# Second-layer expert weights fetched two experts at a time

**Trace summary.** How to read it: one execution, slowest core, us unless ns; L and a number is a source line. 1 busy time by engine, 2 the same in 40 slices (tenths; PEclk the granted TensorE clock), 3 DMA queues, 4 the chain that set the end, 5 groups by cost and what they waited for, 6 DMA issues and landing times.

```text
span 1168.4 us, 14359 instructions; the slowest of 8 cores (1151.5 to 1168.4 us)
## 1 busy us (share of the span) xinstructions
PE 913.2 (78%) x4528; PEld 420.7 (36%) x4528; DVE 823.7 (71%) x748; ACT 346.3 (30%) x884; POOL 25.4 (2%) x51
## 2 busy tenths in 40 slices
PE   4899999999566667999998989966574738565675
PEld 2455544444333333444443434422221313222232
DVE  6365269999999998666666656656575757566775
ACT  3567646666356654333331330000000000000000
POOL 1112000000000000000000000000000000000000
PEclk9999999999899998999999989987688868788898
DMA  9999959899798879999999999999999999999996
GB/s 235 206 334 260 251 164 317 268 338 296 261 342 311 267 256 309 330 312 328 317 328 304 299 289 317 318 303 321 300 313 324 315 317 317 321 322 313 340 320 229
DMA packets 82617, 347.93 MB, mean 298 GB/s; under 512 B 9184, under 2 KB 9568, under 8 KB 64112
## 3 DMA queue, kind: packets, MB, share of 16 engines
q1 hardware_dynamic: 66560, 312.41, 81.5%
q0 software_dynamic: 6768, 17.83, 7.9%
q10 hardware_dynamic: 9216, 16.78, 4.4%
HBM read 349.08 MB, written 8.39 MB: 306 GB/s over the span
## 4 chain that ended last, share of the span: by engine, by line
DMA 52%; DVE 25%; PE 15%; issue 6%; DVEq 1%; SPq 0%; POOL 0%; ACT 0%; ACTq 0%; POOLq 0%
DMA ring<-s 28%; DMA baseB<-s 16%; DVE baseA L338 9%; PE ps L701 9%; DVE baseB L317 5%; PE ps L727 5%; DVE baseA L317 4%; DMA wq_s<-s 3%; DMA qy<-gw 2%; DVE small L432 2%; DMA wk_s<-s 1%; DMA baseB<-s2t 1%; PE ps L622 1%; DVE wq_s L452 1%; DVE kh L371 1%
## 5 line engine op out<-in xcount | busy, mean ns | idle before, releaser
L338 DVE SCALAR_TENSOR_TENSOR baseA<-ring,small,baseA 128x1024 f32<-128x1024 f32 (+1 forms) x102 | 129.4, 1269 | 72.9 <-DMA ring<-s 69.6
L338 DVE SCALAR_TENSOR_TENSOR baseA<-baseB,small,baseA 128x1024 f32<-128x1024 f32 (+1 forms) x96 | 119.0, 1240 | 66.9 <-DMA baseB<-s 57.6
L317 DVE SCALAR_TENSOR_TENSOR baseB<-ring,small,baseB 128x2048 f32<-128x2048 f32 x44 | 103.3, 2349 | 27.5 <-DMA ring<-s 26.4
L317 DVE SCALAR_TENSOR_TENSOR baseA<-ring,small,baseA 128x2048 f32<-128x2048 f32 x42 | 98.7, 2350 | 26.4 <-DMA ring<-s 24.3
L639 PE MATMUL ps<-wv_s,xn 128*128 128x512 bf16 (+1 forms) x304 | 74.3, 389 | 8.3 <-ACT wq_s L569 8.1
L564 ACT ACTIVATE wq_s<-ps,small 112x128 bf16<-112x128 f32 (+1 forms) x152 | 53.1, 361 | 70.1 <-DVE small L432 70.1
L775 PE MATMUL ps<-xn,gm 128*128 128x512 bf16 x320 | 71.2, 387 | 0.6 <-ACT qy L575 0.6
L701 PE MATMUL ps<-xn,qy 128*128 128x512 bf16 x256 | 61.7, 394 | 4.9 <-DMA qy<-gw 3.6
L791 PE MATMUL ps<-xn,wq_s 128*128 128x512 bf16 x256 | 57.6, 387 | 5.1 <-ACT xn L591 2.8
L727 PE MATMUL ps<-xn,wq_s 128*128 128x512 bf16 x256 | 61.5, 387 | 0.0
L359 DVE TENSOR_SCALAR kh<-kh,small 128x1024 bf16<-128x1024 f32 (+1 forms) x33 | 26.9, 815 | 46.9 <-ACT small L478 46.9
(11 more groups left out here) (146 smaller groups left out, 1344.9 us busy)
## 6 DMA issues: line engine op xcount, KB each, us to landing
ring<-s SPq DMA_DIRECT2D x94, 1024.0 KB, 7.7
ring<-s SPq DMA_DIRECT2D x108, 512.0 KB, 7.9
baseB<-s SPq DMA_DIRECT2D x106, 512.0 KB, 7.6
wq_s<-s SPq DMA_DIRECT2D x34, 512.0 KB, 8.1
kh<-x SPq DMA_DIRECT2D x32, 512.0 KB, 11.1
baseA<-s SPq DMA_DIRECT2D x31, 512.0 KB, 7.4
kh<-s SPq DMA_DIRECT2D x11, 1024.0 KB, 10.6
wq_s<-s SPq DMA_DIRECT2D x8, 1024.0 KB, 10.4
```

The source lines that it names most:

```text
L317: v.scalar_tensor_tensor(dst, block1(n), s(S_G + e), base1[p % 2], op0=ALU.mult, op1=ALU.add).then_inc(S["v_merge"], 1)
L338: v.scalar_tensor_tensor(dst[:, 0:cols], ring2[SLOT2[n]][:, at:at + cols], s(S_G + e), base2[g % 2][:, 0:cols], op0=ALU.mult, op1=ALU.add) ...
```

**Starting point.**

| | before |
|---|---|
| median of 3 | 1170.81 us (1170.73 to 1176.58) |
| profiled execution | 1169.96 us, span 1168.4 us (core 1, the slowest; the cores 1151.5 to 1168.4) |
| TensorE busy | 913.2 us, 78% |
| VectorE busy | 823.7 us, 71% |
| ScalarE busy | 346.3 us, 30% |
| DMA, mean over the span | 347.93 MB, 298 GB/s |
| chain that ended last | DMA 52%, VectorE 25%, TensorE 15% |

**Computes.**

```python
xn = _layernorm(x)
x = x + attention(xn) + ffn(xn)        # attention: window of 16, 8 heads, RMS-normed q and k
# ffn, for every batch row b:
h = relu(x @ gate_w1.T + gate_b1)
g = (h @ gate_w2.T + gate_b2).mean(axis=1)             # one weight per expert, 8 experts
mW1 = W1 + einsum('be,efh->bfh', g, TW1);  mb1 = b1 + g @ Tb1
mW2 = W2 + einsum('be,ehf->bhf', g, TW2);  mb2 = b2 + g @ Tb2
u = gelu(x @ mW1.T + mb1)
out = u @ mW2.T + mb2
```

**Modification.** The expert blocks of the second layer come in pairs: one transfer brings two experts (1 MB, 8 KB a row) into one place. There are two such places up to the 32nd transfer (the end of the eighth group) and three from then on, the third in what held the fifth small place and the two wo places. wo gets one place, in what was the seventh merged place, so seven merged places stay; wo is loaded after 24 of the first layer's blocks, and then whenever the last one has been multiplied. Merges still take one expert each.

```diff
-    ring2 = [R[0][:, 0:2048].bitcast(F32), R[0][:, 2048:4096].bitcast(F32),
-             A[1][:, 0:2048].bitcast(F32), A[1][:, 2048:4096].bitcast(F32),
-             WQ[:, 4096:6144].bitcast(F32)]
+    ring2 = [R[0].bitcast(F32), A[1].bitcast(F32), WQ[:, 4096:8192].bitcast(F32)]
     m2 = ([R[1][:, i * 1024:(i + 1) * 1024] for i in range(4)] + [cb[:, 256 + i * 1024:1280 + i * 1024] for i in range(2)]
-          + [WV[:, 6144:7168], WV[:, 7168:8192]])
-    NM2 = 8
+          + [WV[:, 7168:8192]])
+    NM2 = 7
...
-    FIVE = 80
+    NG2 = 33
+    THIRD = 32
 
     def slot2(n):
-        return n % 4 if n < FIVE else (n - FIVE + 4) % 5
-
-    SLOT2 = [slot2(n) for n in range(256)]
+        return n % 2 if n < THIRD else (n - THIRD + 2) % 3
+
+    SLOT2 = [slot2(n) for n in range(4 * NG2)]
...
     def merged2(n):
-        return n + 1 if n < 248 else 248 + 2 * (n - 247)
-    wo = [WQ[:, 6144:7168], WQ[:, 7168:8192]]
+        return 2 * (n + 1)
+
+    wo = WV[:, 6144:7168]
...
-            for e in range(8):
-                n = 8 * g + e
-                if n < 2:
+            for e in range(0, 8, 2):
+                n = 4 * g + e // 2
+                if n == 0:
                     q.wait_ge(S["v_merge"], 126)
-                elif n < 4:
+                elif n == 1:
                     q.wait_ge(S["v_merge"], 128)
-                elif n == FIVE:
+                elif n == THIRD:
                     q.wait_ge(S["t_f1"], 28)
                 else:
                     q.wait_ge(S["v_merge"], 128 + merged2(before2(n)))
-                q.dma_start(out=ring2[SLOT2[n]], in_=s2_d[g, :, 1 + e]).then_inc(S["d_s2%d" % SLOT2[n]], 16)
+                q.dma_start(out=ring2[SLOT2[n]].rearrange("p (e c) -> p e c", c=1024), in_=s2_d[g, :, 1 + e:3 + e]
+                            ).then_inc(S["d_s2%d" % SLOT2[n]], 16)
...
-            if ht < 2:
-                q.wait_ge(S["t_f1"], 28)
+            if ht == 0:
+                q.wait_ge(S["t_f1"], 24)
             else:
-                q.wait_ge(S["t_fin"], ht - 1)
-            q.dma_start(out=wo[ht % 2], in_=wo_d[ht]).then_inc(S["d_wo%d" % (ht % 2)], 16)
+                q.wait_ge(S["t_wo"], ht)
+            q.dma_start(out=wo, in_=wo_d[ht]).then_inc(S["d_wo"], 16)
...
-        n = m if g < 31 else 248 + (m - 248) // 2
+        n = m // 2
         cols = 1024 if g < 31 else 512
-        at = 0 if g < 31 else 512 * (e % 2)
+        at = cols * (e % 2)
```

More of the change, by code:

```diff
@@ L171, in build_program @@
              + ["d_pbase0", "d_pbase1"] + ["d_pblk%d" % i for i in (0, 1, 2, 7, 8)]
-             + ["d_b20", "d_b21"] + ["d_s2%d" % i for i in range(5)]
-             + ["d_xr%d" % i for i in range(4)] + ["d_st%d" % i for i in range(4)] + ["d_wo0", "d_wo1"]
+             + ["d_b20", "d_b21"] + ["d_s2%d" % i for i in range(3)]
+             + ["d_xr%d" % i for i in range(4)] + ["d_st%d" % i for i in range(4)] + ["d_wo"]
              + ["v_st", "v_ag", "v_xn", "v_hb", "v_pr", "v_gr", "v_g", "v_mb", "v_merge", "v_kh", "v_khs",
@@ L178, in build_program @@
                 "t_tr", "t_gate", "t_g", "t_proj", "t_kh", "t_ssqh", "t_ssq", "t_v", "t_s", "t_pt", "t_y",
-                "t_f1", "t_f2", "t_fin"])
+                "t_f1", "t_f2", "t_wo", "t_fin"])
     S = {n: stack.enter_context(nc.semaphore(n)) for n in names}
@@ L256, in sync_prog @@
             for e in range(0, 8, 2):
-                n = 248 + 4 * (g - 31) + e // 2
+                n = 4 * g + e // 2
                 q.wait_ge(S["v_merge"], 128 + merged2(before2(n)))
-                q.dma_start(out=ring2[SLOT2[n]].rearrange("p (e c) -> p e c", c=512), in_=st_d[g - 31][:, 1 + e:3 + e]
+                q.dma_start(out=ring2[SLOT2[n]][:, 0:1024].rearrange("p (e c) -> p e c", c=512), in_=st_d[g - 31][:, 1 + e:3 + e]
                             ).then_inc(S["d_s2%d" % SLOT2[n]], 16)
@@ L333, in merge2 @@
                 v.wait_ge(S["t_s"], NU)
-            if g in (6, 7):
+            if g == 6:
                 v.wait_ge(S["t_f1"], 24)
@@ L812, in tensor_prog @@
                     if qt == 0:
-                        t_.wait_ge(S["d_wo%d" % (ht % 2)], 16 * (ht // 2 + 1))
+                        t_.wait_ge(S["d_wo"], 16 * (ht + 1))
                         for k in range(8):
                             for ch in range(4):
-                                t_.matmul(banks[ch], wo[ht % 2][:, k * 128:(k + 1) * 128],
-                                          qy3[:, k, 512 * ch: 512 * (ch + 1)], start=False, stop=False)
+                                mm = t_.matmul(banks[ch], wo[:, k * 128:(k + 1) * 128],
+                                               qy3[:, k, 512 * ch: 512 * (ch + 1)], start=False, stop=False)
+                        mm.then_inc(S["t_wo"], 1)
                     if qt == 3:
```

**Predicted.** The prediction took the weight stream to bound the kernel from 623 us on. It summed 1171 + 6 (two places starving the stream) - 2.5 (longer rows) to about 1174 us, range 1158 to 1188.

**Outcome.** The edit cost 1.8% of the run time.

The kernel became slower: 1193.8 us median (1190.08 to 1198.52) against 1171.81 us (1170.73 to 1176.58) in the same comparison, a ratio of 1.0178 with a 95% interval of 1.0139 to 1.0217. The profiled execution took 1193.82 us; its slowest core, core 3, had a span of 1192.2 us, 23.8 us more than core 1 before.

The account below looks back on a forecast made before the run.

Parts of the forecast that it names:

- What bounds the kernel: From 623 us to the end, the weight stream binds; bytes, merges and matmuls stay the same, so only its rate counts.
- The two-place stretch can lose: Some eight groups of 4.72 MB: 17.0 us a group against 15.4, 13 us in all, of which 6 us were taken.
- the 15.4: Two-place stretch: the time in us a group takes at the 307 GB/s of the kernel before.
- The gain of 2.5 us from 8 KB rows: Over the 400 us with three places: 1 MB transfers run at 320 GB/s against 318, giving back about 2.5 us.
- The larger hope of 327 GB/s: If 8 KB rows reach DMA share 0.99, 327 GB/s take some 11 us off, about 1160 us; chance of faster 0.27.
- Three places lose nothing: With three places a transfer may take 11.1 us at 318 GB/s, so no loss is expected there.
- seven merged places and one wo place are enough: The eighth merged place and second wo place are not missed, as TensorE keeps up with the merges.
- The way to slower: Two places starve the stream in full and the last, half-filled places do too: 1186 us; chance of slower 0.33.

**Why the prediction was wrong.**

The prediction gave 1174 us: a loss of 6 us where only two places serve the stream, and a gain of 2.5 us from longer rows later. The kernel took 1193.8 us.

The main cause of the measured outcome: for the first eight groups of the second layer the same 2 MB of memory were two places of 1 MB instead of four of 512 KB. A place is free again only when its whole megabyte has landed and both experts in it have been merged, and meanwhile the stream ran dry again and again (on core 3 no byte moved from 646.0 to 649.25 us). It fell from 307 to 258 GB/s between 640 and 740 us, and the eight groups took 149.6 us instead of 128.1. With four small places put back for these groups alone, and all else of the change kept, the ratio to the kernel before was 1.0015 (0.9983 to 1.0047), where the change has 1.0178 (1.0210 in a second comparison).

- **What bounds the kernel.** The prediction said that from 623 us on only the rate of the weight stream moves the end. Right: TensorE and VectorE did the same work, and 21.5 of 25.4 us of the mean span are the starved stretch.
- **The two-place stretch can lose.** The mechanism was right, and the step that failed is the size of this term: 6 us stood in the sum and 21.5 were measured. The prediction estimated a turn of 8.5 us for a place (landing 5.7, two merges 2.6, issue 0.2), a loss of 13 us in eight groups, and then said that "landing can be quicker with less in flight; I take half, 6 us". Landing was not quicker. A megabyte took 6.3 to 6.5 us in the median with two places between 640 and 740 us, and the two merges 2.67 us. The measured turn was 149.6 / 16 = 9.35 us, 0.85 more than estimated: 13.6 us in sixteen turns. The kernel before took 128.1 us for these groups and not 8 x 15.4 = 123.2, which takes 4.9 us off: the 307 GB/s behind the 15.4 count every transfer, and only 28.81 of the 30.73 MB in that stretch were these weights. 13 + 13.6 - 4.9 = 21.7 us, where 6 stood in the sum.
- **Why half could not be taken.** The 5.7 us was built on 4.1 us, the earliest landing of a 512 KB load, and was halved in its effect because that load had "other transfers under way". It had next to none but its own pair. SyncE's queue on core 1 before, and the DMA view of 619 to 629 us in slices of 0.25 us:

```profile
615.37 1.02 SPq L252 DMA_DIRECT2D ring<-s  x2
623.28 0.80 SPq L252 DMA_DIRECT2D baseB<-s  x2
```

```profile
GB/s 377 344 410 377 393 442 410 442 410 393 442 410 426 279 164 49 49 33 16 16 0 33 115 49 131 147 311 360 442 377 393 393 410 442 393 426 410 426 442 393
```

From 622.75 to 625.25 us the stream ran at 131 GB/s at most and down to 0: the load issued at 623.28 met an almost idle stream, and the rate rose again some 2 us after its issue. So 4.1 us was already a landing with little in flight, and having less in flight was no ground for taking half off. Under the stream, medians were there to be read: between 640 and 740 us, half a megabyte took 5.6 to 6.6 us before.
- **Which part of the pair costs.** With two transfers of 512 KB and 4 KB rows into each place, but landing and release by pairs, the eight groups took 149.5 us, as with one transfer of 1 MB (148.6 to 150.9): the rows are not the cause. Letting each half be merged as it lands, with the release still by pairs, shortened them to 140.3 us; releasing each half by itself brought them to 127.0. So waiting for the whole landing is worth 8 to 9 us and waiting for both merges 13 us. With two places kept for sixteen groups instead of eight, the next eight lost another 22 to 24 us.
- **The gain of 2.5 us from 8 KB rows.** Not there. From 800 to 1100 us the stream ran at 316 GB/s after and 318 before, at a DMA share of 0.99 in both. The larger hope of 327 GB/s, priced at 11 us, is refuted by the same figures: 8 KB rows reached the share of 0.99 and still ran at 316. The Trainium skill, page "DMA: Bandwidth & Descriptors", section "Rules for kernel authors", asks for at least 1 MiB per DMA for the highest bandwidth; here 512 KB had the same rate with five places (318 GB/s) as 1 MB with three (316).
- **Three places lose nothing; seven merged places and one wo place are enough.** Right within what can be told: the kernel that keeps all three and undoes the early pairs is at 1.0015, at most 1.0047.
- **The way to slower.** It was named, at 1186 us: two places that starve the stream in full, and the last, half-filled places too. It was the right rival, still 8 us too small, mostly for the reason above, and it deserved to be the likeliest case: its own sum of 13 us was worked out from rows, and the half taken off it was not. Its second part is seen as well: the last half group took 8.8 us against 7.1, though no run puts the places there back to tell the cause.

**What to carry to other kernels.**

Count a buffer's turn: issue, landing as the median of that stretch shows it, and all the work that must end before the buffer is free. The places times their bytes, over that turn, must exceed the rate of the stream. Here 2.1 MB over a turn of 9.35 us are 224 GB/s of expert blocks, where the kernel before took 262 (4.19 MB in 16.0 us). With the memory fixed, halving the number of places by doubling each one lengthens every turn by the extra work and the extra landing. In this kernel that cost 21.5 us with two places left; with three of 1 MB in place of five of 512 KB it cost nothing that could be told from noise, and gained nothing. An engine that is half idle can still set that rate, when its work stands inside the turn: shorter merges alone took 9.6 us off the eight groups.

**What the runs showed of the hardware.**

- With few places a 1 MB load took hardly longer to land than one of 512 KB: 6.3 to 6.5 us with two places of 1 MB, 5.6 to 6.6 us with four of 512 KB (medians of 640 to 740 us). In the full stream from 800 to 1100 us it was 9.8 to 10.3 us with three places of 1 MB and 8.2 to 8.8 us with five of 512 KB.
- A load issued into an idle stream moved its first bytes some 2 us after its issue: 2.2 us for the load issued at 647.09 us after the change.
- Between gaps the stream ran faster than it held over any stretch of 100 us (307 to 326 GB/s): slices of 2.5 us at 377 to 413 between slices of 26 to 79. The mean was still 258 GB/s, so the gaps were not made up.
- Rows of 8 KB and of 4 KB streamed alike, 316 and 318 GB/s at a DMA share of 0.99 (three places of 1 MB, five of 512 KB).
- The same kernel differs between comparisons: the kernel before took 1171.81 us in one, 1181.0 and 1182.1 us on the chips of the other two. What makes the difference was not looked into.
